# Graph network kernel: index row and two message products in PSUM, edge coefficients made in the first attention pass

### What is the reference?

```python
h = relu(layernorm(x))
h = transformer_conv(h, ...)          # layer 1, 4 heads of 32
h = transformer_conv(h, ...)          # layer 2
x = x + h
# in transformer_conv, for every edge:
#   kj = k[src] + w_e * We ; vj = v[src] + w_e * We
#   alpha = <q[dst], kj> / sqrt(32); softmax over the edges of one dst
#   out[dst] += softmax * vj ;  plus x @ Ws + bs
h = relu(layernorm(x))                # 32 scalars and 32 vectors of 3
# for every edge, with edge_attr_9 = (1 + 3 + 5 values):
#   summand = sum over 5 paths of W3j * h[src] * edge_attr * weight
#   out[dst] += summand
x = x + out / sqrt(10)
```

### What was edited?

Coefficients are no longer laid out by slot of a step but by chunk. The first stage drops them: it gathers only destinations and weights, and ScalarE copies the weights. In the first attention pass every group of eight steps now loads the attributes of 8 chunks, ScalarE makes 11 of the 13 coefficient columns and the scaled halves of two sums, VectorE finishes these two, and ScalarE stores them. In the message pass SyncE loads the coefficients of eight chunks at a time into a ring as those chunks come free, and allows a gather when it is 10 chunks ahead of the landed one and not 3; ScalarE copies the 3 x 13 coefficients of each step to PSUM, where it copied those of eight steps at once. In attention the index row that the one-hot comparison reads is a float copy in PSUM. In the message pass the first of three products is written straight to its place in SBUF, and the other two to PSUM; each addition then reads one operand from either. TensorE takes its block number out of the one record row that is left.

```diff
-                for buf, tab in ((rows_d, "dst_t"), (rows_w, "ew_t"), (rows_a, "attr_t")):
+                for buf, tab in ((rows_d, "dst_t"), (rows_w, "ew_t")):
...
+                act.activation(wr[:, here].rearrange("p (n r) -> p n r", r=C)[:, :, r], pw[r][:, 0, :], ACT.Copy).then_inc(ew, 1)
...
+            if fetch and j % HALF == 0:
+                sp.wait_ge(fetched[j // HALF], 16 * (2 * m + q + 1))
             sp.nop(nofuse=True)
             sp.sem_inc(S["landed"], 1)
 
-            t = (2 * m + q) * RING + j + AHEAD
-            if static and not RING <= t < NT:
+            t = (2 * m + q) * RING + j + ahead
+            if not RING <= t < NT:
                 continue
             end = nc.values_load(lastr[0:1, bass.ds(t - RING, 1)], engines=(mybir.EngineType.SP,), min_val=0,
                                  max_val=lastr.shape[1] + P, skip_runtime_bounds_check_because=CLAMPED)
             freed(sp, end)
             sp.nop(nofuse=True)
             sp.sem_inc(S["free"], 1)
+            if fetch and (t % HALF == HALF - 1 or t == NT - 1):
+                fetch(sp, t // HALF)
...
+        iota_ps = p_ps[:, P:2 * P]
...
+            def coefficients(g, ch):
+
+                if ch == 0:
+                    act.wait_ge(S["attr"][g % 2], 16 * (g // 2 + 1))
+                    if g >= 2:
+                        act.wait_ge(S["cst"][g % 2], 16 * (g // 2))
+                    for d, (_, _, (a, w)) in enumerate(double):
+                        act.activation(second[:, d, :], attr[:, g % 2, a, :], ACT.Copy, scale=w).then_inc(S["c2"], 1)
+                for col, a, w in single[2 * ch:2 * ch + 2]:
+                    act.activation(coef[:, g % 2, :, col], attr[:, g % 2, a, :], ACT.Copy, scale=w).then_inc(S["c1"], 1)
+                if ch == NCH - 1:
+                    act.wait_ge(S["c1"], len(single) * (g + 1))
+                    act.wait_ge(S["cd"], len(double) * (g + 1))
+                    act.nop(nofuse=True)
+                    act.dma_start(env["coef_d"][:, g * T:(g + 1) * T, :], coef[:, g % 2, :, :]).then_inc(S["cst"][g % 2], 16)
+                    attributes(g + 2)
...
-                dve.tensor_tensor(oh[:, s:s + C, :], iota_b[:, :].unsqueeze(1).to_broadcast((P, C, P)),
+                dve.tensor_tensor(oh[:, s:s + C, :], iota_ps.unsqueeze(1).to_broadcast((P, C, P)),
                                   dlr[:, tiles(m, q, ch, C)].unsqueeze(2).to_broadcast((P, C, P)),
                                   ALU.is_equal).then_inc(S["oh"], 1)
...
+            def two_terms(g):
+
+                dve.wait_ge(S["c2"], len(double) * (g + 1))
+                for d, (col, (a, w), _) in enumerate(double):
+                    dve.scalar_tensor_tensor(out=coef[:, g % 2, :, col], in0=attr[:, g % 2, a, :], scalar=w, in1=second[:, d, :],
+                                             op0=ALU.mult, op1=ALU.add).then_inc(S["cd"], 1)
...
+                    if ch == LAG and g < GC:
+                        two_terms(g)
...
-        prod = sb("prod", [P, 2, C, 4, 3, MUL])
+        prod = c.enter_context(nc.psum_tensor("m_prod", [P, 2, 4, 4, 2, MUL], F32))
...
+            def fetch(sp, half):
+                q, n = half % 2, min(HALF, NT - half * HALF) * C
+                sp.dma_start(co[:, q * HALF * C:q * HALF * C + n, :],
+                             env["coef_d"][:, half * HALF * C:half * HALF * C + n, :]).then_inc(cl[q], 16)
+
+            sp.dma_start(mrec[:, :], env["mrec_d"]).then_inc(ld, 16)
+            relay(nc, sp, S, L, NT, idx, env["src_p"], lastr, freed, HALF + 2, fetch, cl)
...
                     last.then_inc(sq, 1)
                     landed(act, chunk)
+                    if n or ch >= 2:
+                        act.wait_ge(rd, done(*back(m, q, ch)[:2], NCH, back(m, q, ch)[2]))
+                    act.activation(co_ps[:, ch % 2, 0:C * NCOEF],
+                                   co[:, bass.ds(first, C), :].rearrange("p r k -> p (r k)"), ACT.Copy).then_inc(cs, 1)
                     for r in range(C):
                         s = ch * C + r
-                        act.activation(vals[:, ch % 2, r, 0:D], hv[:, bass.ds(first + r, 1), :], ACT.Copy, scale=co[:, q, s, 12:13])
+                        act.activation(vals[:, ch % 2, r, 0:D], hv[:, bass.ds(first + r, 1), :], ACT.Copy,
+                                       scale=co[:, bass.ds(first + r, 1), 12])
...
                     landed(dve, chunk)
-                    s0 = ch * C
+                    dve.wait_ge(cs, done(m, q, NCH, ch + 1))
                     here = bass.ds(first, C)
-                    by_vector = hv[:, here, MUL:4 * MUL].unsqueeze(2).to_broadcast((P, C, 4, 3 * MUL))\
-                        .rearrange("p r k (i u) -> p r k i u", i=3)
-                    by_coef = cp[:, q, s0:s0 + C, 0:12].rearrange("p r (k i) -> p r k i", i=3).unsqueeze(4)\
-                        .to_broadcast((P, C, 4, 3, MUL))
-                    dve.tensor_tensor(prod[:, ch % 2, :, :, :, :], by_vector, by_coef, ALU.mult).then_inc(pr, 1)
+                    out = vals[:, ch % 2, :, D + 96:MW].rearrange("p r (k u) -> p r k u", k=4)
+                    dve.tensor_tensor(prod[:, ch % 2, 0:C, :, :, :],
+                                      hv[:, here, 2 * MUL:4 * MUL].unsqueeze(2).to_broadcast((P, C, 4, 2 * MUL))
+                                      .rearrange("p r k (i u) -> p r k i u", i=2),
+                                      cp[:, ch % 2, :, 4:12].rearrange("p r (k i) -> p r k i", i=2)
+                                      .unsqueeze(4).to_broadcast((P, C, 4, 2, MUL)), ALU.mult).then_inc(pr, 1)
+                    dve.tensor_tensor(out, hv[:, here, MUL:2 * MUL].unsqueeze(2).to_broadcast((P, C, 4, MUL)),
+                                      cp[:, ch % 2, :, 0:4].unsqueeze(3).to_broadcast((P, C, 4, MUL)), ALU.mult).then_inc(pr, 1)
 
                     dve.tensor_tensor(vals[:, ch % 2, :, D:D + 96].rearrange("p r (k u) -> p r k u", k=3),
                                       hv[:, here, 0:MUL].unsqueeze(2)
                                       .to_broadcast((P, C, 3, MUL)),
-                                      cp[:, q, s0:s0 + C, 9:12].unsqueeze(3).to_broadcast((P, C, 3, MUL)),
+                                      cp[:, ch % 2, :, 3:6].unsqueeze(3).to_broadcast((P, C, 3, MUL)),
                                       ALU.mult).then_inc(a1, 1)
                     upcoming = record(dve, mybir.EngineType.DVE, *((m, q, ch + 1) if ch + 1 < NCH else
                                                                    (m, 1, 0) if q == 0 else (m + 1, 0, 0)))
-                    out = vals[:, ch % 2, :, D + 96:MW].rearrange("p r (k u) -> p r k u", k=4)
-                    flat = lambda i: prod[:, ch % 2, :, :, i, :]
-                    dve.wait_ge(pr, done(m, q, NCH, ch + 1))
-                    dve.tensor_tensor(out, flat(0), flat(1), ALU.add).then_inc(p01, 1)
+                    dve.wait_ge(pr, 2 * done(m, q, NCH, ch + 1))
+                    dve.tensor_tensor(out, out, prod[:, ch % 2, 0:C, ::-1, 0, :], ALU.add).then_inc(p01, 1)
                     if before:
                         add_sums(*before, col)
                     dve.wait_ge(p01, done(m, q, NCH, ch + 1))
-                    dve.tensor_tensor(out, out, flat(2), ALU.add).then_inc(rd, 1)
-
+                    dve.tensor_tensor(out, out, prod[:, ch % 2, 0:C, ::-1, 1, :], ALU.add).then_inc(rd, 1)
```

More of the change, by code:

```diff
@@ L42 @@
 AHEAD = 3
+HALF = RING // 2
 REC = 3
@@ L76, in ring_groups, with coef_groups, coef_column @@
     return ceil_div(nt, RING)
+def coef_groups(nt):
+    return ceil_div(nt * C, T)
+def coef_column(k, i):
+    return 4 + 2 * (3 - k) + (i - 1) if i else k
 def slot_uses(nt, j):
@@ L129, in wigner_112, with build @@
     return r / np.linalg.norm(r)
-def build(nc, x_p, src_p, dst_t, dlast, ew_t, attr_t, weights, out):
+def build(nc, x_p, src_p, dst_t, dlast, ew_t, attr_p, weights, out):
     n_rows = x_p.shape[0]
@@ L137, in build @@
     SP = NBLK * P * C
-    assert NT + NBE <= MASK and n_rows == NBE * P and dst_t.shape[0] == NT + 1 and G >= 6 and NBE >= 4 and NT >= 6 * RING
+    assert NT + NBE <= MASK and n_rows == NBE * P and dst_t.shape[0] == NT + 1 and G >= max(6, coef_groups(NT) + 2) and NBE >= 4 and NT >= 6 * RING
     def scratch(name, shape, dt):
         return nc.dram_tensor(name, shape, dt, kind="Internal").ap()
-    coef_d = scratch("slot_coef", (P, SP, NCOEF), F32)
+    coef_d = scratch("chunk_coef", (P, coef_groups(NT) * T, NCOEF), F32)
     rec_d = scratch("step_records", (REC, NBLK, P), F32)
+    mrec_d = scratch("message_records", (1, NBLK * P), I32)
     kv_d = [scratch(f"kv{l}", (NBE * P, 2 * D), F32) for l in range(2)]
@@ L188, in step_tables @@
     dlr, wr, rec, lastr = env["dlr"], env["wr"], env["rec"], env["lastr"]
[L189 to L192, removed]
     R = C * P
@@ L221, in step_tables @@
         rows_w = sb("rows_w", [P, 2, R])
-        rows_a = sb("rows_a", [P, 2, 9 * R])
         rows_df = sb("rows_df", [P, R])
```

(100 more changed lines are left out.)

19 lines of the change are left out of this document (8 added, 11 removed).

### What did one profiled run look like?

One profiled execution on the slowest core, in us unless ns is written; L12 is line 12 of the kernel. 1 busy time (PEld: TensorE's weight loads), 2 busy tenths in 40 slices (PEclk: granted clock), 3 DMA queues, 4 the chain that ended last, 5 costly groups with the idle time before them and its releaser, 6 DMA issues. The chain is left out here.

```text
span 6909.7 us, 131642 instructions
## 1 busy us (share of the span) xinstructions
PE 4529.4 (66%) x26486; PEld 3376.8 (49%) x26486; DVE 5897.9 (85%) x15548; ACT 3507.9 (51%) x11229; POOL 4766.9 (69%) x4814
## 2 busy tenths in 40 slices
PE   4666667677777666666677777742556666666668
PEld 3555555556666545555556665631323333333336
DVE  4677888889999867788888999987888899999996
ACT  5333334444444223333344444446667777778885
POOL 2577777777777257777777777724777777777772
PEclk7788999999999978998999999976999999999999
DMA  5433333333333343333333333323222222222222
GB/s 203 142 101 101 103 103 103 102 104 102 104 104 103 91 133 102 102 103 102 102 102 102 103 104 103 104 88 119 57 59 58 59 58 59 59 59 59 59 59 86
DMA packets 311498, 650.57 MB, mean 94 GB/s; under 512 B 94408, under 2 KB 169687, under 8 KB 309450
## 3 DMA queue, kind: packets, MB, share of 16 engines
q0 software_dynamic: 217104, 581.09, 29.7%
q1 hardware_dynamic: 82394, 48.94, 2.4%
q10 hardware_dynamic: 11232, 12.47, 0.7%
HBM read 571.58 MB, written 70.59 MB: 93 GB/s over the span
## 5 line engine op out<-in xcount | busy, mean ns | idle before, releaser
L823 POOL DMA_INDIRECT e_kv<-kv,e_idx x3126 | 3111.1, 995 | 967.1 <-issue 915.9
L1451 PE MATMUL m_agg<-m_vals,m_oh 128*128 128x352 f32 x3708 | 1272.8, 481 | 923.5 <-DVE m_vals L1507 923.3
L823 POOL DMA_INDIRECT m_hv<-h_planar,m_idx x1563 | 1527.4, 977 | 484.0 <-issue 463.2
L985 PE MATMUL e_agg<-e_vals,e_ohf 128*128 128x136 f32 x7488 | 1259.6, 308 | 458.5 <-DVE e_vals L1140 413.8
L1451 PEld LDWEIGHTS m_agg<-m_vals,m_oh 128*128 128x128 f32 x3708 | 666.7, 193 | 1529.3 <-issue 1260.8
L985 PEld LDWEIGHTS e_agg<-e_vals,e_ohf 128*128 128x128 f32 x7488 | 1032.2, 203 | 640.6 <-ACT e_vals L1052 409.3
L1063 ACT ACTIVATE e_qw<-e_q_ps 128x12 f32<-128x12 f32 x1248 | 240.0, 192 | 2123.0 <-DVE e_prod L1123 2112.0
L975 PE MATMUL e_q_ps<-qtab,e_ohT 128*128 x7488 | 1168.8, 297 | 26.9 <-ACT e_ohT L1038 26.5
L1123 DVE TENSOR_TENSOR e_prod<-e_kv,e_q_ps 128x384 f32<-128x384 f32 x1248 | 681.3, 546 | 464.7 <-SPq L794 401.2
L975 PEld LDWEIGHTS e_q_ps<-qtab,e_ohT 128*128 128x128 f32 x7488 | 1051.1, 209 | 41.4 <-issue 40.0
L964 PE MATMUL e_ohT_ps<-ident_b,e_oh 128*128 128x128 bf16 x3744 | 451.6, 233 | 807.0 <-DVE e_oh L1108 804.4
(11 more groups left out here) (180 smaller groups left out, 5486.1 us busy)
## 6 DMA issues: line engine op xcount, KB each, us to landing
e_kv<-kv,e_idx POOLq DMA_INDIRECT x3126
kv<-n_kvs POOLq DMA_DIRECT2D x28, 896.0 KB, 4.9
m_hv<-h_planar,m_idx POOLq DMA_INDIRECT x1563
n_xin<-x_p SPq DMA_DIRECT2D x28, 448.0 KB, 4.1
skip<-n_kvs POOLq DMA_DIRECT2D x28, 448.0 KB, 5.6
n_sin<-skip SPq DMA_DIRECT2D x28, 448.0 KB, 4.9
slot_coef<-o_co SPq DMA_DIRECT2D x5, 2496.0 KB, 7.8
m_co<-slot_coef ACTq DMA_DIRECT2D x78, 156.0 KB
```

Of the source, the lines that this page charges most:

```text
L823: pool.indirect_dma_start(out=ring[:, s, :], out_offset=None, in_=table, in_offset=bass.IndirectOffsetOnAxis(ap=idx[:, q * RING * C + s:q ...
L985: last = pe.matmul(agg[:, ch % 2, 0:OW], ohf[:, ch % 2, r, :], vals[:, ch % 2, r, :], start=(r == 0), stop=(r == C - 1))
L1451: last = pe.matmul(agg[:, ch % 2, 0:MW], oh[:, ch % 2, r, :], vals[:, ch % 2, r, :], start=(r == 0), stop=(r == C - 1))
```

### What were the times without the change?

| what | us |
|---|---|
| time, median of 3 | 6902.28 |
| profiled execution, its own time | 6911.34 |
| its span in the trace | 6909.7 |
| busy: TensorE 4529.4, VectorE 5897.9, ScalarE 3507.9, GpSimd 4766.9 | |
| gathers of attention 3126, of the message pass 1563; shortest 0.945 and 0.943, median 0.949 and 0.947 | |
| ScalarE copies of coefficients in the first stage: 55, mean 0.874; first and last start | 31.7 and 91.4 |
| GpSimd clears a table at the start of the first node phase, after 40.9 idle: 11.2 | |
| VectorE busy in 1900 to 2100 (late in the first attention pass) | 191.69 |
| VectorE's waits in 300 to 2300, for the chunk that SyncE announces, ahead of the scores | 184.5 |

### Faster or slower?

Change in run time: -1.7%.

The changed kernel takes 6781.49 us (median of 4 runs, 6779.37 to 6782.58) against 6901.03 us: a ratio of 0.9827, with a 95% interval of 0.981 to 0.9844.

What follows compares the result with a forecast made beforehand. The prediction took GpSimd's gather queue to bound all three edge passes, with VectorE full late in the message pass. Minus 70, minus 48, plus 10 and plus 60 gave minus 48: 6854 us, range 6785 to 6910.

Steps and rivals of the forecast that it cites:

- The half: Attention passes: index row in PSUM removes about half of the 45 ns mean gather excess on 3,126 gathers, minus 70 us.
- the 50: First stage: without the tables' five rounds of coefficient work it should end near 50 us instead of 98.
- total of plus 60: Message pass: net loss of 60 us, from plus 75 late in it and a gain of 15 earlier.
- loop and operation together: Message pass: waiting for ScalarE's copy and a split product make steps about 3.3 us, not 3.12, over some 440: plus 75.
- the quicker gathers: Earlier part of the message pass: gathers no longer held up, a gain of 15 us.
- minus 48: First stage: gain of 48 us from dropping coefficient work; the sum of all predicted terms is also minus 48.

### Why the kernel got faster, and why the prediction came out too high

**The main cause.** The kernel became 119.5 us faster (6901.03 to 6781.49), and the main cause is that gathers in the attention passes are no longer held up by VectorE: in the profiled executions these passes gave 119.1 us, while the other parts of the change nearly cancel (63.8 us less in the first stage, 50.1 more in the message pass and 4 more elsewhere, 10 less in all). The gather queue on GpSimd paces both passes. An undisturbed gather takes 0.95 us and the next follows 0.30 us later; the mean was 995 ns because a gather that started within the one-hot comparison, which read both its inputs from SBUF, ended late by what was left of the comparison 0.12 us after the gather's start (of 578 such gathers with more than 0.15 us of the comparison to go, 558 took over 0.98 us). With only the index row moved to PSUM, and everything else as before, the mean fell to 947 ns (none of 636 gathers so placed took over 0.98 us), the two passes took 2032.7 and 2028.1 us instead of 2095.7 and 2097.6, and the kernel took 6777.88 us. With the row as a float copy in SBUF it stayed at 6900.0 us, so the type is not the reason. The comparison itself takes 547 ns with the row in SBUF and 545 with it in PSUM: VectorE gained next to nothing, the queue beside it did.

The Trainium skill, page "SBUF — State Buffer", section "Who interferes with whom", says that a VectorE instruction with two SBUF inputs contends with a GpSimd instruction that reads SBUF, and that one with at most one SBUF input outside its two-port modes does not. The trace agrees: the gathers take their row numbers from an SBUF tile, one that started 0.06 us into a comparison took 1.30 us in the kernel before, and with the row in PSUM one that started 0.06 us into a comparison took 0.95.

**The step that failed.** The prediction gave the index row about half of the 45 ns by which the mean attention gather lay over the undisturbed one, minus 70 us, and added 10 for the coefficient work moved into the first pass. With only the row moved to PSUM, nearly all of it went, 995 to 947 ns, and 132.5 us over both passes (63.0 + 69.5); the changed kernel gained 119.1 there (59.1 + 60.0). The term was 59 us too small. The half was a guess where the trace of the kernel before had the answer: the gathers that met a comparison hold 138 of the 145 us by which all attention gathers together exceed their median of 949 ns. The prediction also expected less late in the passes, where VectorE was busy 192 of 200 us. That cost little: the changed kernel issues 160 gathers in 200 us at 1800 to 2000, with VectorE at 192.31, but VectorE works 65 us on after the last gather of a pass where it worked 54, so 11 us of each pass's gain went there.

**The first stage.** The prediction had it end near 50 us instead of 98. It ended at 36.2 instead of 100.0, 63.8 us earlier: another 16 us that were missed. Right in kind: by the trace the coefficients came last in it before, with a last copy at 91.4 us, its store at 92.3 and the end of the stage at 100.0. But the 50 named nothing that would end the stage then; it was VectorE's last operation on the step records, which ended at 35.7. No kernel was run for this term alone.

**The message pass.** The prediction said that it would lose about 60 us, because the products wait for a ScalarE copy placed behind squares that wait for the matmuls two steps back. It lost 50.1 us (2031.6 to 2081.7), and the mechanism was right: from the last addition of a step to the products of the step after next 3.38 us pass, as predicted, and the late step takes 3.25 us where 3.3 was predicted and 2.98 was measured before. With the copy ahead of the squares the pass takes 2010.3 us, 71.4 less, so the loop costs 71 us. With the two products back in SBUF it takes 2117.8 us, so the products in PSUM give 36 us; the prediction had put 15 on that. What is left, 50 - 71 + 36 = 15 us, can be laid to the sixth VectorE operation of a step only if the effects add; it is a remainder and was not run alone. How large each is depends on what else paces the pass. In the kernel with the copy ahead of the squares the sizes are others: from its first to its last gather it takes 52.5 us less than the kernel before (1951.1 against 2003.6), and VectorE works 57 us on after the last gather where it worked 26. The operation was priced too high: 0.15 us a step by the sum of the durations, but the step of a full VectorE went from 2.98 to 3.05 us. So the total of plus 60 came near 50 in part by luck: loop and operation together were put at 75 and came to 86 by this account, the quicker gathers at 15 and came to 36.

**What it comes to.** The predicted terms were minus 70, minus 48, plus 10 and plus 60, in all minus 48 us; the traces show minus 119, minus 64 and plus 50, and 4 us more elsewhere, in all minus 129 between the two profiled executions, and the timed runs minus 119.5. The direction was right, the forecast of 6854 us was 72.5 us too high, and 6781.49 lies 3.5 us below the range. That the row alone gives as much as the whole change is no proof that the other parts are idle: they give 64 us in the first stage and take 50 in the message pass and 13 in the attention passes (132.5 - 119.1; single passes of like code differ by 3 to 6 us between kernels), and with the copy put first the kernel takes 6707.48 us.

### What carries over to other kernels?

Where GpSimd issues indirect gathers back to back and they pace the kernel, look at the longest of them against VectorE's timeline. If they begin within large VectorE operations with two SBUF inputs, try one input of each from PSUM; the VectorE operation need not get faster for the kernel to gain, here 1.8%. When an engine's small copy becomes the input of the pacing engine in every step, put it ahead of the work that waits for a later event: its place in the order, not its 0.18 us, cost 71 us here. Take the cost of one more operation from start-to-start spacing. Before you give a cause a share of a queue's excess time, count in the trace how much of the excess lies in the transfers that met it: here 138 of 145 us, where a guess said half.

### What did the runs show of the hardware?

- A gather that starts within a VectorE operation with two SBUF inputs ends later, by the stretch from 0.12 to 0.13 us after its own start to that operation's end (558 of 578 in attention and 312 of 316 in the message pass took over 0.98 us where more than 0.15 us of the operation was left). If the operation starts in the gather's first 0.16 us, the gather was mostly not delayed (51 of 135 in attention, by up to 0.55 us, and none of 258 in the message pass). One PSUM operand in place of an SBUF one ends it: none of 636 and none of 379. Float or 16 bits in SBUF makes no difference (993 against 995 ns).
- Even a hold-up of 48 ns in the mean of a 1.25 us cadence shows in the end time: 48 ns on 3,126 gathers is 150 us. The gathers of the two passes ran 150 us shorter with the row in PSUM, from the first to the last of each pass, and 132.5 us came back in the passes; the rest went into the work that VectorE still had after the last gather.
- A VectorE comparison over 128x384 elements took 545 ns with its index row in PSUM and 547 with it in SBUF. The starts of operations that follow each other without a wait lie about 0.09 us closer than their durations (a 0.95 us product and the next operation 0.87 us apart).
